# A fused attention and feed-forward layer on eight cores: the first phase reordered, and ternary weights made by two one-operand operations through int32

## What was changed

The first phase: the first sum load waits until the first four tiles of x have landed. ScalarE does four sums per pair instead of six, at other places in the loop, and the last 16 after the loop. VectorE scales pair k-1 before it takes the statistics of pair k. The row scales of the keys are made pair by pair inside the loop, instead of in four steps after it. In the first group the evacuation of a unit comes before a sum, not after it, and the later sums are spread a little denser over the slots (134 over 128).

Ternary halves: before, a comparison with -scale/2 wrote 0 or 1 as bf16, and a second, two-operand operation compared with +scale/2 and subtracted the first. Now the weight times the reciprocal of the scale, with a minimum of 1, is written to the same place as int32, and a second one-operand operation takes the maximum with -1 and writes bf16.

TensorE: units of K and Q wait for the first half of their weights, and after 8 of their 16 matmuls for the second.

```diff
--- before.py
+++ after.py
@@ -9,6 +9,7 @@
 
 F32 = mybir.dt.float32
 BF16 = mybir.dt.bfloat16
+I32 = mybir.dt.int32
 AF = mybir.ActivationFunctionType
 ALU = mybir.AluOpType
 AX = mybir.AxisListType.X
@@ -176,6 +177,7 @@
     bck = at("bck", TALL, F32, 120)
     wq = [at(f"wq{i}", 2048, BF16, 128 + 4 * i) for i in range(6)]
     ws = [at(f"ws{i}", 2048, F32, 152 + 8 * i) for i in range(3)]
+    wi = [at(f"wi{i}", 2048, I32, 152 + 8 * i) for i in range(3)]
     ss = [at(f"ss{i}", 2048, F32, 176 + 8 * i) for i in range(2)]
     os_ = [at(f"os{i}", NT * 256, BF16, 192 + 4 * i) for i in range(2)]
     xkb = (64, 72, 80, 88, 128, 136, 192, 96)
@@ -212,8 +214,8 @@
     with contextlib.ExitStack() as st:
         xT = [st.enter_context(nc.psum_tensor(f"xT{i}", [P, 1024], BF16)) for i in range(6)]
     with contextlib.ExitStack() as st:
-        st.enter_context(nc.psum_tensor("xT_again", [P, 2048], F32))
-        bcp = [st.enter_context(nc.psum_tensor(f"bcp{i}", [P, 512], F32)) for i in range(2)]
+        st.enter_context(nc.psum_tensor("xT_again", [P, 3072], F32))
+        bcp = st.enter_context(nc.psum_tensor("bcp", [P, 512], F32))
         scp = st.enter_context(nc.psum_tensor("scp", [P, 512], F32))
     with contextlib.ExitStack() as st:
         sp_ = st.enter_context(nc.psum_tensor("sp", [P, 2048], F32))
@@ -313,6 +315,8 @@
             s.dma_start(out=idf[:, :], in_=ident_f[:, :]).then_inc(ld_const.sem, ld_const.up(None, 16))
             s.dma_start(out=msk[:, :], in_=mask[:, :]).then_inc(ld_const.sem, ld_const.up("all", 16))
             for n in range(NA):
+                if n == 0:
+                    s.wait_ge(ld_x.sem(3), ld_x.full(3))
                 if n >= 5:
                     s.wait_ge(a_sum.sem, a_sum.at(n - 5))
                 dst = (ws + ss)[n % 5]
@@ -369,7 +373,7 @@
 
             for n in range(N1 + NPJ + N2):
                 if n < 2:
-                    g.wait_ge(a_sum.sem, a_sum.at(44))
+                    g.wait_ge(a_sum.sem, a_sum.at(43 + n))
                 else:
                     g.wait_ge(a_sum.sem, a_sum.at(NA + n - 2))
                 g.dma_start(out=ss[n % 2][:, :], in_=piece_src(NA + n)).then_inc(ld_sum2.sem(n), 16)
@@ -505,13 +509,12 @@
                         v.wait_ge(p_w2.sem, p_w2.at(m - 4))
                 if h == 0:
                     v.wait_ge(ld_w.sem(n), ld_w.full(n))
-                dst = piece_dst(n, lo, hi)
-                src = ws[n % 3][:, lo:hi]
-                v.tensor_scalar(dst, src, wsc[:, 4 + col:5 + col], None,
-                                ALU.is_lt).then_inc(v_tern.sem, v_tern.up())
+                near = wi[n % 3][:, lo:hi]
+                v.tensor_scalar(near, ws[n % 3][:, lo:hi], wsc[:, 4 + col:5 + col], 1.0, ALU.mult,
+                                ALU.min).then_inc(v_tern.sem, v_tern.up())
                 v.wait_ge(v_tern.sem, v_tern.n)
-                v.scalar_tensor_tensor(dst, src, wsc[:, 8 + col:9 + col], dst,
-                                       ALU.is_gt, ALU.subtract).then_inc(v_tern.sem, v_tern.up((n, h)))
+                v.tensor_scalar(piece_dst(n, lo, hi), near, -1.0, None,
+                                ALU.max).then_inc(v_tern.sem, v_tern.up((n, h)))
 
             def wscale_sum(col, lo, hi):
                 v.wait_ge(a_sum.sem, a_sum.at(hi - 1))
@@ -523,10 +526,8 @@
                 v.tensor_scalar(wsc[:, col:col + 1], src, 1.0 / count, eps, ALU.mult,
                                 ALU.max).then_inc(v_small.sem, v_small.up())
                 v.wait_ge(v_small.sem, v_small.n)
-                v.tensor_scalar(wsc[:, 4 + col:5 + col], wsc[:, col:col + 1], -0.5, None,
-                                ALU.mult).then_inc(v_small.sem, v_small.up())
-                v.tensor_scalar(wsc[:, 8 + col:9 + col], wsc[:, col:col + 1], 0.5, None,
-                                ALU.mult).then_inc(v_small.sem, v_small.up(("wsc", col)))
+                v.reciprocal(wsc[:, 4 + col:5 + col], wsc[:, col:col + 1]).then_inc(
+                    v_small.sem, v_small.up(("wsc", col)))
                 v.wait_ge(v_small.sem, v_small.n)
 
             v.memset(kc[:, 0:1], MAGIC).then_inc(v_small.sem, v_small.up())
@@ -612,28 +613,31 @@
                     v.tensor_copy(xq1T[:, hh * 1024:(hh + 1) * 1024],
                                   xT[4 + hh][:, :]).then_inc(v_xT.sem, v_xT.up((p, 2, hh)))
 
-            v.wait_ge(ld_const.sem, ld_const.at("all"))
+            def bck_diag(p):
+                if p >= 1:
+                    v.wait_ge(p_bc.sem, p_bc.at(p - 1))
+                else:
+                    v.wait_ge(ld_const.sem, ld_const.at("all"))
+                for j in range(2):
+                    v.tensor_scalar(dg[:, j * P:(j + 1) * P], idf[:, :], amq[:, 3 * p + j:3 * p + j + 1], None,
+                                    ALU.mult).then_inc(v_bck.sem, v_bck.up(("dg", p)))
+
+            def bck_evac(p):
+                v.wait_ge(p_bc.sem, p_bc.at(p))
+                v.tensor_copy(bck[:, p * 256:(p + 1) * 256], bcp[:, 0:256]).then_inc(v_bck.sem, v_bck.up(p))
+
             for k in range(NP + 2):
                 if k >= 2:
                     x_quant(k - 2)
+                if 1 <= k <= NP:
+                    x_scale(k - 1)
+                    v.wait_ge(v_small.sem, v_small.at(("xsc", k - 1)))
+                    bck_diag(k - 1)
                 if k < NP:
                     x_stats(k)
-                if 1 <= k <= NP:
-                    x_scale(k - 1)
                 if k >= 2:
                     x_evac(k - 2)
-
-            for q in range(4):
-                if q >= 1:
-                    v.wait_ge(p_bc.sem, p_bc.at(q - 1))
-                for i in range(4):
-                    t = 4 * q + i
-                    c = 3 * (t // 2) + t % 2
-                    v.tensor_scalar(dg[:, i * P:(i + 1) * P], idf[:, :], amq[:, c:c + 1], None,
-                                    ALU.mult).then_inc(v_bck.sem, v_bck.up(("dg", t)))
-                v.wait_ge(p_bc.sem, p_bc.at(q))
-                v.tensor_copy(bck[:, q * 512:(q + 1) * 512], bcp[q % 2][:, :]).then_inc(v_bck.sem, v_bck.up(q))
-
+                    bck_evac(k - 2)
             wscale_sum(0, 0, NA)
             wscale_fin(0, scp[:, 0:1], 3.0 * C * C, 1.0e-5)
             v.tensor_tensor(wsc[:, 16:17], wsc[:, 0:1], wsc[:, 0:1], ALU.mult).then_inc(v_small.sem, v_small.up())
@@ -893,14 +897,17 @@
 
             a.wait_ge(v_small.sem, v_small.at("kc"))
             for k in range(NP + 1):
+                if k >= 1:
+                    for n in range(4 * (k - 1), 4 * (k - 1) + 2):
+                        sum_a(n)
+                    x_scaled(k - 1)
                 if k < NP:
-                    for n in range(6 * k, 6 * k + 3):
+                    x_center(k)
+                if k >= 1:
+                    for n in range(4 * (k - 1) + 2, 4 * k):
                         sum_a(n)
-                    x_center(k)
-                    for n in range(6 * k + 3, 6 * k + 6):
-                        sum_a(n)
-                if k >= 1:
-                    x_scaled(k - 1)
+            for n in range(4 * NP, NA):
+                sum_a(n)
 
             def qv_evac(gr, j):
                 u = 20 * gr + j
@@ -916,13 +923,10 @@
                                      AF.Copy, scale=dqv[:, t:t + 1]).then_inc(a_qv.sem, a_qv.up((gr, j)))
 
             a.wait_ge(v_small.sem, v_small.at("dqv"))
-            for n, j in zip(range(10), (4, 5, 10, 11, 12, 13, 14, 15, 16, 17)):
-                sum_b(n)
+            for n, j in enumerate((4, 5, 10, 11, 12, 13, 14, 15, 16, 17, 18, 19)):
                 qv_evac(0, j)
-            for n in range(10, 16):
-                sum_b(n)
-                if n < 12:
-                    qv_evac(0, 8 + n)
+                if n < 10:
+                    sum_b(n)
 
             for sg in range(NSLOT + 2):
                 g, s = divmod(sg, 16)
@@ -946,7 +950,8 @@
                     a.activation(os_[gr % 2][:, i * 256 + hd * P:i * 256 + hd * P + P], op[:, 0:P], AF.Copy,
                                  scale=rinv[:, so % 4:so % 4 + 1]).then_inc(a_o.sem, a_o.up(so))
                 if sg < NSLOT:
-                    sum_b(16 + sg)
+                    for n in range(10 + 134 * sg // 128, 10 + 134 * (sg + 1) // 128):
+                        sum_b(n)
                 if g < 7:
                     for j in fillers(s):
                         if 4 <= j < 6 or j >= 10:
@@ -1041,7 +1046,13 @@
         @block.tensor
         def _(te):
             te.wait_ge(ld_const.sem, ld_const.at("all"))
+            te.wait_ge(v_small.sem, v_small.at("ones"))
             for p in range(NP):
+                te.wait_ge(v_bck.sem, v_bck.at(("dg", p)))
+                if p >= 1:
+                    te.wait_ge(v_bck.sem, v_bck.at(p - 1))
+                te.matmul(bcp[:, 0:256], ones[:, :], dg[:, 0:256], start=True, stop=True).then_inc(
+                    p_bc.sem, p_bc.up(p))
                 for j in range(2):
```

(15 more changed lines are left out.)

## What the kernel has to compute

```python
xn = layernorm(x)                                # x: (4, 2048, 2048), fp32
act_quant(x):    s = 127 / max(max|x| per row, 1e-5);  round(x * s) clipped / s
weight_quant(w): m = max(mean|w|, eps);  clip(round(w / m), -1, 1) * m   # ternary
bitlinear(x, w) = act_quant(x) @ weight_quant(w).T
# attention: 16 heads of 128, causal
q, k, v = split(bitlinear(xn, w_qkv))            # w_qkv: (6144, 2048)
o = softmax(mask(q @ k.T * 128**-0.5)) @ v
attn = bitlinear(o, w_proj)                      # w_proj: (2048, 2048)
# feed-forward; each of its bitlinears normalises its input first
h = gelu(bitlinear(layernorm(xn), w1) + b1)      # w1: (8192, 2048)
ffn = bitlinear(layernorm(h), w2) + b2           # w2: (2048, 8192)
out = x + attn + ffn
```

## Baseline

| what | value |
|---|---|
| time, median of 3 runs | 2326.2 us (2321.08 to 2327.79) |
| profiled execution, its own time | 2317.22 us |
| span of its slowest core | 2315.7 us (cores 2308.4 to 2315.7) |
| TensorE busy with matmuls | 1912.3 us, 83% |
| VectorE busy | 1602.7 us, 69% |
| ScalarE busy | 1068.5 us, 46% |
| GpSimd busy | 367.8 us, 16% |
| mean granted TensorE clock, per core | 0.925 to 0.930 |
| moved by DMA | 527.84 MB, mean 228 GB/s |
| share of the chain that ended last | PE 51%, DVE 17%, DMA 15%, issue 10%, ACT 5% |

### One profiled run, no edit

One profiled execution on the slowest core, in us unless ns is written; L12 is line 12 of the kernel. 1 busy time (PEld: TensorE's weight loads), 2 busy tenths in 40 slices (PEclk: granted clock), 3 DMA queues, 4 the chain that ended last, 5 costly groups with the idle time before them and its releaser, 6 DMA issues.

```text
span 2315.7 us, 35817 instructions; the slowest of 8 cores (2308.4 to 2315.7 us)
## 1 busy us (share of the span) xinstructions
PE 1912.3 (83%) x11984; PEld 1062.6 (46%) x11984; DVE 1602.7 (69%) x2247; ACT 1068.5 (46%) x1621; POOL 367.8 (16%) x544
## 2 busy tenths in 40 slices
PE   0111586999999999998589899999898979999997
PEld 0111353667575675756344444444344434444443
DVE  3567653775766766655749999999977556868682
ACT  3878135666666665656644444444378500000000
POOL 0000001000000001010111111111121241515150
PEclk9755697999999999998689999999999989999998
DMA  9998476677677777666845555666699785757561
GB/s 311 335 328 280 129 259 235 228 252 243 222 240 243 241 244 241 221 220 233 294 142 185 177 189 185 193 203 200 200 295 318 251 294 192 233 173 235 178 232 45
DMA packets 90020, 527.84 MB, mean 228 GB/s; under 512 B 12528, under 2 KB 12784, under 8 KB 38640
## 3 DMA queue, kind: packets, MB, share of 16 engines
q1 hardware_dynamic: 38448, 264.42, 34.4%
q0 software_dynamic: 46784, 244.35, 31.6%
q10 hardware_dynamic: 4608, 16.78, 2.6%
HBM read 475.17 MB, written 50.33 MB: 227 GB/s over the span
## 4 chain that ended last, share of the span: by engine, by line
PE 51%; DVE 17%; DMA 15%; issue 10%; ACT 5%; DVEq 1%; POOL 0%; SPq 0%; ACTq 0%; POOLq 0%
PE bk L1262 17%; PE ac L1105 8%; PE ac L1092 8%; PE ac L1098 5%; DMA ss<-w 4%; PE bk L1220 3%; DMA ss<-wa 3%; DVE wr L510 3%; DVE wr L513 3%; DMA hq_d<-qb 3%; PE tp L1138 2%; PE op L1151 2%; PE sp L1125 2%; DMA ws<-wa 2%; DVE zz L721 2%
## 5 line engine op out<-in xcount | busy, mean ns | idle before, releaser
L1220 PE MATMUL bk<-wr,xf 128*128 128x512 bf16 x2048 | 453.0, 384 | 20.1 <-DVE wr L513 18.8
L1262 PE MATMUL bk<-w2q,hqT 128*128 128x512 bf16 x2048 | 451.8, 382 | 20.6 <-DVE w2q L513 13.7
L862 ACT ACTIVATE ss<-ss 128x2048 f32<-128x2048 f32 x162 | 309.1, 1908 | 127.7 <-DMA ss<-w 86.5
L1262 PEld LDWEIGHTS bk<-w2q,hqT 128*128 128x128 bf16 x2048 | 201.3, 98 | 270.8 <-issue 36.2
L1220 PEld LDWEIGHTS bk<-wr,xf 128*128 128x128 bf16 x2048 | 201.4, 99 | 267.8 <-issue 34.8
L936 ACT ACTIVATE pr<-sp,nb,qs 128x2048 bf16<-128x2048 f32 (+7 forms) x128 | 167.8, 1311 | 199.0 <-DVE nb L689 198.3
L686 DVE TENSOR_REDUCE mx<-sp 128x1 f32<-128x2048 f32 (+7 forms) x128 | 173.7, 1357 | 100.4 <-PE sp L1126 99.7
L1105 PE MATMUL ac<-wq,xqT 128*128 128x256 bf16 x2048 | 234.6, 275 | 9.9 <-ACT vv L915 6.5
L1092 PE MATMUL ac<-xqT,wq 128*128 128x512 bf16 x1024 | 234.1, 385 | 6.3 <-DVE wq L513 6.0
L513 DVE SCALAR_TENSOR_TENSOR wr<-ws,wsc,wr 128x1024 bf16<-128x1024 f32 x160 | 205.5, 1285 | 16.7
L1105 PEld LDWEIGHTS ac<-wq,xqT 128*128 128x128 bf16 x2048 | 200.1, 99 | 34.9 <-issue 10.9
(11 more groups left out here) (142 smaller groups left out, 2399.4 us busy)
## 6 DMA issues: line engine op xcount, KB each, us to landing
ss<-w POOLq DMA_DIRECT2D x128, 1024.0 KB, 7.0
ws<-w SPq DMA_DIRECT2D x128, 1024.0 KB, 5.9
ws<-wa SPq DMA_DIRECT2D x78, 1024.0 KB, 10.5
ss<-wa SPq DMA_DIRECT2D x18, 1024.0 KB, 17.0
xs<-x_all POOLq DMA_DIRECT2D x16, 1024.0 KB, 17.9
ss<-wp POOLq DMA_DIRECT2D x16, 1024.0 KB, 6.7
h_d<-hr POOLq DMA_DIRECT2D x128, 128.0 KB, 2.4
ws<-wp SPq DMA_DIRECT2D x16, 1024.0 KB, 6.9
```

The costliest lines, as they stand in the source:

```text
L862: a.activation(buf[:, :], buf[:, :], AF.Abs, accum_out=cs[:, n:n + 1]).then_inc(a_sum.sem, a_sum.up(n))
L1220: m = te.matmul(bk[u % 6][:, :], xf[t][:, cc * P:(cc + 1) * P], wr[f % 2][:, cc * 512:(cc + 1) * 512], start=(cc == 0), stop=(cc == CC - 1))
L1262: m = te.matmul(bk[t][:, :], hqT[q][t][:, (fc % 16) * P:(fc % 16 + 1) * P], w2q[n % 4][:, e * 512:(e + 1) * 512], start=(fc == 0), stop=(f ...
```

## Measured

Change in run time: -2.5%.

The kernel after takes 2265.3 us (median; 2263.58 to 2271.1), against 2324.9 us before in the same comparison: ratio 0.9749, 95% interval 0.9726 to 0.9772, 60 us faster. The profiled execution of after has a span of 2264.5 us on its slowest core.

What follows compares the result with a forecast made beforehand. The prediction took the phase before the first projection and VectorE's ternary work as the limits. Savings of 30 + 5 + 18 + 9 + 3 = 65 us, a little taken back by the clock, gave 2263 us, range 2238 to 2294.

Steps and rivals of the forecast that it cites:

- First phase, forecast 30 us off: Before the first projection: pairs of about 23 us ending near 210 us, then 16 sums; ternary work near 237 us, not 269.
- First group, forecast 5 us: First attention group's projections: half waits and evacuations ahead of sums give about 5 us more.
- Cost of a ternary half, forecast 1.45 us: VectorE, each ternary half: int32 forms at the one-operand pace, 0.6 us less, 384 times, 220 us of VectorE, partly on path.
- The rival, int32 operands at the pace of the two-operand form: Ternary halves 0.5 us longer where VectorE limits, some 75 us against 35 saved early: 2366 us; slower given 0.06.
- w1 stage, forecast 18 us: w1 stage, VectorE nearly full: TensorE's 18.8 us of waits for ternary weights, about 18 us come back.
- Last attention group, forecast 9 us off: Last attention group: one ternary half per slot on the chain to the exponentials, 16 slots x 0.6, about 9 us saved.
- w2, forecast 3 us: w2 stage: bound by TensorE, so only 3 us saved.
- what was held back for the clock: Whole kernel: the clock may take a little of the 65 us saving back; 2 us held back.

## Review

### Why the prediction was right

The forecast of 2263 us was 2 us off, and faster was right. The 60 us have two causes that lie in different places: the first QKV matmul came 27.7 us sooner, because the new loop brings the pairs of x tiles to their end 61 us sooner, and the w1 stage became 25.4 us shorter, because a ternary half costs VectorE 1.44 us instead of 2.03. With the old ternary operations put back the kernel took 2296.0 us and its w1 stage 480.6 us, as before, so the reordering and the half waits without them save 29.9 us. With the int32 form alone in the old kernel it took 2288.1 us, so that form saves 37.8 us by itself. That the total came so near owes something to luck: several terms below were wrong both ways. The stage times are means over the eight cores of one profiled execution.

- **First phase, forecast 30 us off, measured 27.7.** The size was nearly right; the way there was not as forecast. Pairs were expected every 23 us with an end near 210 us, and the last 16 sums at 2.1 us each behind them; by these terms the ternary work would start at 244 us, 25 us sooner than before, and not at the 237 us that the forecast took. Pairs took 20.1 us, VectorE was done at 191 us, and then waited 50.65 us for the sums. Those took 54 us, from 187.7 to 241.6 us on ScalarE's timeline, where 16 x 2.1 is 34. A sum took 1.9 us when its data was there, and 22 us were waits for DMA, which moved 315 GB/s at a share of 0.96. Two errors cancelled. With six sums per pair at the new places the DMA share stayed at 0.93 or more up to 250 us, the first QKV matmul came at 230.6 us and the kernel took 2253.2 us.
- **What brought the pairs forward** is the loop of sums on ScalarE. Before, twelve sums stood ahead of the first scaling, and it came at 71.2 us; with two ahead of it, at 39.3 us. With the old loop put back into the changed kernel it came at 70.9 us again. The wait that lets x load first wasn't needed: without it the kernel took 2265.2 us, and the first pair was ready 5.6 us sooner.
- **What made a pair take 20.1 us instead of 24.2** is four sums per pair in place of six, given the new places: six sums at the new places gave 24.7 us per pair, with DMA busy at a share of 0.94 to 1.00. The places count too: the old loop in the changed kernel, six sums at the old places, gave 28.8 us per pair and 2308.2 us in all, its chain a ring of statistics, centring, three sums, scaling, rounding and maximum. Four sums at the old places weren't tried.
- **The row scales of the keys**, once a tail of 14 us from 251.7 to 266.1 us on VectorE, now end with the pairs. With 50 us of waiting for the sums behind them they can't be on the path. With six sums per pair, where no such wait is left, it was 5.4 us from the last transposes to the first QKV matmul, against 22.6 before.
- **First group, forecast 5 us, measured 1.3.** Half waits and evacuations ahead of sums brought little: with the old ternary operations put back this stage took 85.3 us, against 87.0 before. TensorE was already busy for 77.1 of 90 us there (from 270 us on), which left less to win. This term was too large. The int32 form alone in the old kernel shortened the stage by 2.7 us.
- **Cost of a ternary half, forecast 1.45 us, measured 0.75 + 0.69.** The rival, int32 operands at the pace of the two-operand form, fell. The page "VectorE: DVE Perf Modes" of the Trainium skill says in its section "What auto-detection actually checks" that the engine takes its mode of two elements per cycle through both ports if a single source and the destination are in SBUF and their outermost dimensions are even or equal; it puts no condition on the data type of that mode. The 694 ns of the int32 to bf16 operation beside the 1285 ns of the old two-operand one agree with it.
- **w1 stage, forecast 18 us, measured 25.4.** The mechanism was right: in a stretch of 200 us VectorE was busy 185.4 us and TensorE 183.8; after, TensorE was busy 198.5 us and VectorE 172.5. Over the whole stage TensorE's idle time fell from 22.1 to 3.9 us, which is the 18 us of the forecast. The other 7.3 us are TensorE's busy time, 458.6 to 451.3 us for the same matmuls, at a granted clock of 0.98 before and 1.00 after in most cores. The forecast had this gain of the clock the other way round: it held 2 us back for it.
- **Last attention group, forecast 9 us off, measured 4.2 us more.** This step failed. TensorE's 34.4 us of waits for the exponentials were read as a chain through VectorE's ternary halves. But VectorE sat idle between its operations there. ScalarE ran a sum ahead of the exponential, and the sum waited for its load. The trace of before had it already (24.7 us of such waits from 1070 to 1173 us):

```profile
1094.87 1.91 ACT L862 ACTIVATE ss<-ss 128x2048 f32<-128x2048 f32 x1 [3.20 <-DMA ss<-w]
...
1096.78 0.76 ACT L936 ACTIVATE pr<-sp,nb,qs 128x512 bf16<-128x512 f32 x1
1097.78 1.44 PE L1125 MATMUL sp<-kT,qT 128*128 128x512 bf16 x3 [2.65 <-ACT pr L936]
```

  On the timeline of after:

```profile
1086.59 1.91 ACT L866 ACTIVATE ss<-ss 128x2048 f32<-128x2048 f32 x1 [5.98 <-DMA ss<-w]
1088.50 0.97 ACT L940 ACTIVATE pr<-sp,nb,qs 128x768 bf16<-128x768 f32 x1
...
1089.71 1.23 PE L1133 MATMUL sp<-kT,qT 128*128 128x512 bf16 x3 [5.79 <-ACT pr L940]
...
1091.33 1.49 DVE L690 TENSOR_REDUCE mx<-sp 128x1 f32<-128x1280 f32 x1 [6.28 <-PE sp L1134]
```

  With all later sums spread over the first 112 slots and none in the last group, that group fell to 84.2 us, though the kernel lost 21.5 us, because the groups before took more sums. With the old ternary operations the last group took 100.0 us, so the faster halves gave nothing. The four kernels that spread 134 later sums over the 128 slots of attention, with the new ternary form, have 102 to 103 us there, and the two with 128 sums over 128 slots have 96.7 and 98.1; that the denser sums cost these 4 us fits, but it wasn't tried alone.
- **w2, forecast 3 us, measured 0.5, and 3.1 in the projection, for which there was no term.** The seven attention groups, without a term too, gave 1.2.

The terms for the stages after the start were thus 35 us forecast, 27.4 measured by the stage times. The forecast sum, 65 us, was 5 too high by the medians (59.6 us) and about 10 by the stage times (55.1 us, with a profiled execution of before that was 8 us faster than its median). Of the 5 us, 2 were covered by what was held back for the clock, and 1 by the starting time, which was 2326.2 us in the forecast and 2324.9 in the comparison; 2 are left.

### What to carry to other kernels

Freed time of an engine counts only in the stages where that engine is as busy as the bottleneck: 217 us less on VectorE gave 25 us in the one stage where it was at 90% (93% in its busiest part), and none in attention. Where an engine runs in order, look at what stands ahead of the operation that others wait for: the old loop of sums put back cost 43 us here, and a sum that waits for its load delays the exponential behind it. When one part of a phase is made faster, ask at once which other part then ends last: here the DMA of the last 16 sums, and spreading them over the pairs, so that DMA stays at 0.93 or more, gave 12 us more.

### What the runs showed that was not expected

- int32 in SBUF cost VectorE no more than fp32 in these operations: fp32 to int32 with a pointer scalar and two operations took 748 ns for 1,024 columns, the first operation of the old form, fp32 to bf16, 746 ns, int32 to bf16 694 ns.
- Two orders that each look harmless can be slow together: the old loop of sums took 24.2 us per pair in the kernel before and 28.8 us in the changed one, where VectorE scales before the next statistics.
- GpSimd's issues of the stores of h in the w1 stage took 695 ns in the mean after and 541 ns before (128 issues in both); GpSimd holds 0% of the chain that ended last in both, and the cause wasn't looked for.
